# The order of VectorE's work in a ternary FFN: statistics and h_new ahead of the squares

## The diff under test

In VectorE's step the statistics of the next input and h_new move ahead of the squares, so that the squares stand directly before their additions. No instruction is added or taken away.

```diff
                 if s1 and not (isinstance(s1[0], int) and s1[0] == 1):
                     normalise(*s1)
-                if s3:
-
-                    n, p = s3
-                    square_v.begin(dve)
-                    dve.wait_ge(gelu_ready, n * HJ)
-                    reuse(dve, squared, n, 1)
-                    square_v.mark(tt(squares[:], gelu[:, p], gelu[:, p], ALU.mult))
+                if s0 and not (isinstance(s0[0], int) and s0[0] == 1):
+                    ln1_stats(*s0)
                 if s4:
                     n, p = s4
                     dve.wait_ge(r2_ready, n)
...
                         last = stt(h_new[:, p, c, :], down_p[:, c, 0:D], r2[:, c:c + 1], h_b2[:, c, :], ALU.mult, ALU.add)
                     last.then_inc(hn_ready, 1)
-                if s0 and not (isinstance(s0[0], int) and s0[0] == 1):
-                    ln1_stats(*s0)
+                if s3:
+
+                    n, p = s3
+                    square_v.begin(dve)
+                    dve.wait_ge(gelu_ready, n * HJ)
+                    reuse(dve, squared, n, 1)
+                    square_v.mark(tt(squares[:], gelu[:, p], gelu[:, p], ALU.mult))
                 if s3:
 
                     n, p = s3
```

## The program it belongs to

```python
def _L0_ffn_ref(x, ln1_g, ln1_b, W1, b1, ln2_g, ln2_b, W2, b2, sparsity):
    def _layernorm(x, gamma, beta, eps=1e-05):
        mu = jnp.mean(x, axis=-1, keepdims=True)
        var = jnp.mean(jnp.square(x - mu), axis=-1, keepdims=True)
        return (x - mu) * jax.lax.rsqrt(var + eps) * gamma + beta

    def _sparse_ternary_linear(x, W, b, sparsity):
        absW = jnp.abs(W)
        scale = jnp.mean(absW)
        thresh = jnp.quantile(absW, sparsity)
        q = jnp.sign(W) * (absW > thresh).astype(W.dtype)
        return jnp.einsum('bnd,hd->bnh', x, q * scale) + b
    h = _layernorm(x, ln1_g, ln1_b)
    h = _sparse_ternary_linear(h, W1, b1, sparsity)
    h = jax.nn.gelu(h)
    h = _layernorm(h, ln2_g, ln2_b)
    h = _sparse_ternary_linear(h, W2, b2, sparsity)
    return h
...
    h = h + _L0_ffn_ref(_layernorm(h, axis=-1), ...)
```

## Where the time went without the edit

| | |
|---|---|
| time, median of 3 runs | 2991.85 us (2989.03 to 2992.63) |
| the profiled execution: its own time / its span | 2986.6 us / 2984.8 us |
| granted TensorE clock over the span | 0.975 |
| busy over the span: TensorE / VectorE / ScalarE / GpSimd | 92% / 77% / 48% / 56% |
| first and last start of the squares (L1669), 49 of them | 1614.3 / 2083.8 us |
| VectorE's wait at L1657 for the matmuls L1459, 1700 to 2080 us | 82.8 us, 39 times |
| VectorE's wait at L1569 for GpSimd's half of y, 1700 to 2080 us | 31.6 us, 38 times |
| one step: r2 on GpSimd (L1524) | 1811.04, 0.71 us |
| one step: the last addition of squares (L1689) | 1815.89, 0.42 us |
| one step: the matmuls that read its result (L1459) | 1817.84, 0.50 us |

### Profiler output for the unedited kernel

The page is one execution under the profiler, slowest core; times in us unless marked ns, Lnnn a source line. Parts: engine busy times, 40 slices in busy tenths (PEclk is TensorE's granted clock), DMA queues, the critical chain, the costliest instruction groups (busy, mean ns, idle before and its releaser), DMA issues. The chain is left out here.

```text
span 2984.8 us, 80248 instructions
## 1 busy us (share of the span) xinstructions
PE 2744.9 (92%) x27630; PEld 2366.1 (79%) x27630; DVE 2304.6 (77%) x6177; ACT 1441.9 (48%) x3595; POOL 1669.5 (56%) x3503
## 2 busy tenths in 40 slices
PE   5899999999999999999997999998899999999996
PEld 4788888888888888888875888887788888888885
DVE  4888888888888877777765666667777777777775
ACT  2444434444443444444433334333477677677674
POOL 4656656665665656556544666665245545545544
PEclk7999999999999999999988999999899999999997
DMA  4111111111111111111104212121111111111110
GB/s 102 34 47 32 46 35 35 45 35 45 32 46 34 35 46 34 47 32 39 31 9 106 61 58 63 55 63 50 28 37 34 35 34 35 34 34 34 34 34 22
DMA packets 255356, 126.73 MB, mean 42 GB/s; under 512 B 140116, under 2 KB 253524, under 8 KB 255188
## 3 DMA queue, kind: packets, MB, share of 16 engines
q1 hardware_dynamic: 255284, 125.81, 16.4%
HBM read 90.26 MB, written 29.04 MB: 40 GB/s over the span
## 5 line engine op out<-in xcount | busy, mean ns | idle before, releaser
L501 PE MATMUL bank_four<-a_xf_t,a_w_gu 96*128 96x256 f32 x1568 | 372.6, 381 | 0.7 <-ACT a_xf_t L786 0.7
L501 PEld LDWEIGHTS bank_four<-a_xf_t,a_w_gu 96*128 96x128 f32 x1568 | 287.2, 191 | 45.2 <-ACT a_xf_t L786 0.9
L1454 PE MATMUL bank_four<-b_w_centred,b_gelu 128*128 128x193 f32 x1176 | 207.6, 332 | 29.2 <-DVE b_h_new L1677 16.7
L1454 PEld LDWEIGHTS bank_four<-b_w_centred,b_gelu 128*128 128x128 f32 x1176 | 194.0, 191 | 39.8 <-ACT b_gelu L1489 21.0
L559 PE MATMUL bank<-a_w_tok,a_pixels 128*128 128x192 f32 x1176 | 205.2, 332 | 11.8 <-DMA a_pixels<-pixels 9.0
L1489 ACT ACTIVATE b_gelu<-bank,b_b,b_scale 128x256 f32<-128x256 f32 x147 | 72.4, 562 | 290.0 <-PE bank L1429 290.0
L1011 DVE TENSOR_TENSOR a_scores<-bank_four,a_mask 128x384 f32<-128x384 f32 x392 | 189.6, 545 | 24.7 <-PE bank_four L513 24.6
L559 PEld LDWEIGHTS bank<-a_w_tok,a_pixels 128*128 128x128 f32 x1176 | 194.1, 193 | 17.0 <-issue 16.8
L706 ACT ACTIVATE a_up_tanh<-bank_four 128x256 f32<-128x256 f32 x196 | 75.5, 385 | 260.4 <-PE bank_four L501 260.4
L2221 POOL TENSOR_TENSOR c_h_new<-c_o,c_f_hb 128x384 f32<-128x384 f32 x49 | 48.9, 998 | 189.9 <-DVE c_o L2339 189.9
L850 POOL TENSOR_TENSOR a_qk_c<-a_qk_n,a_rows_in 128x192 f32<-128x192 f32 x196 | 117.5, 629 | 62.2 <-DVE a_qk_n L1175 62.2
(11 more groups left out here) (362 smaller groups left out, 8460.8 us busy)
## 6 DMA issues: line engine op xcount, KB each, us to landing
residual<-a_h_new SPq DMA_DIRECT2D x49, 192.0 KB, 2.1
b_h_in<-residual SPq DMA_DIRECT2D x49, 192.0 KB, 2.4
b_h_res<-residual SPq DMA_DIRECT2D x49, 192.0 KB, 2.6
residual<-b_h_new SPq DMA_DIRECT2D x49, 192.0 KB, 2.0
c_h_in<-residual SPq DMA_DIRECT2D x196, 48.0 KB, 2.1
c_h_res<-residual SPq DMA_DIRECT2D x196, 48.0 KB, 2.1
out<-c_h_new SPq DMA_DIRECT2D x196, 48.0 KB, 1.9
a_pixels<-pixels SPq DMA_DIRECT2D x14, 588.0 KB, 4.5
```

The source lines that it names most:

```text
L501: last = pe.matmul(gu_p[j % 2][:, part * N2:(part + 1) * N2], w_gu[:, k, part, j * 128:(j + 1) * 128], xf_t[:, k, :], start=(k == 0), stop ...
L1454: last = pe.matmul(down_p[:, c, :], gelu[:, p, j, c * 128:(c + 1) * 128], w2_c[:, j, :], start=(j == 0), stop=(j == HJ - 1))
```

## A guess before measuring

TensorE was taken to bound the ternary FFN, stopping each step for h_new; removing 0.45 to 0.5 us of stop per step gave 48 x 0.46 = 22 us, and 2992 - 22 = 2970 us, range 2961 to 2984.

## Measured

The kernel now needs 1.0% less time.

| | before | after |
|---|---|---|
| time, median (range), 6 runs each | 2990.52 us (2984.83 to 2995.08) | 2957.78 us (2957.29 to 2969.16) |
| ratio, 95% interval | | 0.9897 [0.9879, 0.9915] |
| the profiled execution: time / span | 2986.6 / 2984.8 us | 2957.3 / 2955.5 us |
| first and last start of the squares | 1614.3 / 2083.8 us | 1617.2 / 2051.5 us |
| that distance over 48: one step of the ternary FFN | 469.5 / 48 = 9.78 us | 434.3 / 48 = 9.05 us |

The kernel is 32.7 us faster, 1.0%. The forecast was 2970 us with a range down to 2961 us: right in its direction, too small by a third.

The account below looks back on a forecast made before the run.

Parts of the forecast that it names:

- TensorE paces this stage: Ternary FFN, 49 couples of tiles at about 9.8 us each: TensorE's matmuls follow one another almost without a gap.
- its one regular stop: TensorE ahead of the second projection (L1454), waiting for the previous couple's h_new: 19.8 us in 38 steps, 0.52 us each.
- those put down to the GELU: Half of the stop at L1454 is listed under the GELU, but that GELU was done a step earlier; h_new causes it.
- The earlier statistics as a side benefit: GpSimd gets the next statistics some 2 us earlier, named only as an addition to the earlier h_new.
- VectorE's 0.8 us wait for GpSimd: VectorE's wait for GpSimd's half of y goes away, giving h_new over 1 us to spare from the second step.
- The size, 0.46 us a step: TensorE loses 0.45 to 0.5 us of stop per ternary FFN step: 48 x 0.46 = 22 us.
- issue time: Some of TensorE's removed stop ahead of L1454 was expected to remain as issue time; no separate size given.
- h_new over a microsecond early: VectorE's h_new, from the second step on, has over 1 us to spare before TensorE's second projection.
- the sum of squares not on the path: The sum ends at about 1816.4 plus 0.1 us; TensorE asks at about 1817.8, or 1817.3 in the shorter step.
- VectorE not the limit: VectorE waited 2.1 us per step at L1657, so it doesn't become the limit.
- The way to the other side: GpSimd's earlier chain and VectorE's squares slow each other, giving about 3002 us; chance of slower 0.04.
- the forecast's 0.7 us stop: If the sum of squares arrives after the last down matmul, TensorE stops there 0.7 us a step.

## Afterwards

### Why the forecast had the direction right and the size and half of the cause wrong

**The main cause.** A circle of waits through VectorE and GpSimd held each of the 49 steps of the ternary FFN at 9.78 us: GpSimd's chain of scales waited for the statistics, which stood behind 1.75 us of squares and behind h_new, and VectorE waited for that chain's y. TensorE's second projection waited for h_new, but h_new was late because VectorE had waited 0.82 us for that y; the circle through TensorE had 0.82 us to spare and was not the limit. It becomes the limit when the statistics move ahead of the squares and h_new stays behind them. The change moves the squares behind both, so it opens the one circle and keeps the other short; what is left is TensorE's own work, 9.05 us a step. With h_new alone moved ahead the kernel took 3019.7 us, with the statistics alone moved 2991.3 us, in the old order with a second PSUM bank, so that TensorE doesn't wait for h_new, 2993.8 us, against 2994.2 us before; with the second bank and the statistics moved, 2963.6 us.

**"TensorE paces this stage", and its one regular stop is the wait for h_new: wrong for the kernel before, right for the kernel after.** The stop was there, and those put down to the GELU were h_new's too, as the forecast said: with a second PSUM bank both kinds are gone. But with the stop so taken away and VectorE's order kept, the kernel took 2993.8 us, ratio 1.0003 [0.9994, 1.0013]. TensorE was held by the others. It paces the stage only after the change, when its rows fill the steps.

**The earlier statistics as a side benefit ("besides"): wrong, they were necessary.** The forecast saw that VectorE's 0.8 us wait for GpSimd would go and drew nothing from it. In the trace of before GpSimd waited 2.96 us for VectorE and VectorE 0.82 us for GpSimd in the same step; two engines that wait for each other, with no idle time between, are a circle, and its length (4.59 + 5.25 = 9.84 us in the step shown) was the step's. By the forecast's reasoning, moving h_new alone should have brought the same gain. It made the kernel 25.5 us slower, as h_new then took its wait for r2 (0.46 us) into that circle ahead of the squares. That the direction came out right is luck in part: the change also opened the circle that the forecast gave no weight.

**The size, 0.46 us a step: this is the term that failed.** The step fell by 0.73 us (9.78 to 9.05, from the first and last start of the squares), and 0.73 x 48 = 35 us where 22 us were forecast. Whichever wait is opened, the gain ends where TensorE's own work begins, so the sum of TensorE's stops is the right thing to add up, but it was read too small. The forecast took the stop from TensorE's matmul rows (0.45 us in the step shown, 0.52 in the mean) and left a part of it standing as issue time. The weight-load rows of the same instruction showed it in full, lines of before not shown so far, 1700 to 2040 us:

```profile
PEld bank_four L1454 <- ACT b_gelu L1489: 14.5, 18, 0.8
...
PEld bank_four L1454 <- DVE b_h_new L1677: 11.6, 17, 0.7
```

(14.5 + 11.6) / 35 = 0.75 us a step, and after the change the loads of L1454 follow those of the transposes without any gap, so that no issue time was left. The starts agree: from the transposes to the loads of L1454 it was 1.11 us before (1812.69 to 1813.80) and 0.38 us after (1807.90 to 1808.28), 0.73 us less. So does another run: with the statistics alone moved these loads waited 0.64 us a step, and that kernel's step was 0.63 us longer than the changed one's. The ends of matmul rows are modelled in the profile, which is the likely reason why the matmul rows show less; no run tests it. With 0.75 x 48 = 36 us the forecast would have stood at 2956 us, 2 us from the result; that close it is by luck, since the whole kernel gained 32.7 us and not 36.

**h_new over a microsecond early, the sum of squares not on the path, VectorE not the limit: all right.** h_new ended at 1807.24 and the loads of L1454 began at 1808.28. The last addition ended at 1810.81 and TensorE asked for its result at 1812.17. VectorE still waited 2.1 us a step for TensorE.

**The way to the other side, GpSimd's chain and the squares slowing each other: half of it happened, and cost nothing.** Groups of GpSimd's rows, 1700 to 2040 us (busy us, then the mean ns of one), before:

```profile
L1536 POOL TENSOR_TENSOR b_r<-b_r,b_mv 128x2 f32<-128x2 f32 x34 | 6.7, 197 | 2.7
```

and after:

```profile
L1535 POOL TENSOR_TENSOR b_r<-b_r 128x2 f32<-128x2 f32 x37 | 45.4, 1227 | 2.9
...
L1536 POOL TENSOR_TENSOR b_r<-b_r,b_mv 128x2 f32<-128x2 f32 x37 | 33.9, 916 | 2.9
```

GpSimd's work of two elements per partition grew from 0.2 us to 1.2 us beside the squares (L1535) and 0.9 us beside their first addition (L1536). The chain from L1533 to the end of y grew from 5.25 to 6.66 us (1806.65 to 1813.31), yet it began earlier by the squares and h_new, and y was still there before VectorE asked for it. The squares themselves kept their 1.75 us, and their sum, ready at 1810.81, came 1.4 us before TensorE asked for it: the forecast's 0.7 us stop there didn't come.

**What the medians show against the step.** Of the 35 us in the stage, 32.7 stand in the medians and 29.3 in the two profiled spans. The first squares start 2.9 us later after the change, so the last ones start 32.3 us earlier. Between the profiles the last h_new comes 33.7 us earlier and the end only 29.3; the next phase took 4.4 us more. By stretches, before:

```profile
2106.00:2113.00 7.00, 6.46 (x47) 5.47 (x50) 4.98 (x10) 3.04 (x6) 0.75 (x2) 0.53 0.16 42
2113.00:2120.00 7.00, 6.87 (x146) 6.39 (x142) 6.76 (x16) 3.23 (x10) 1.47 (x4) 1.00 0.13 32
```

and after:

```profile
2072.00:2079.00 7.00, 6.13 (x36) 5.26 (x36) 5.18 (x10) 2.67 (x6) 0.74 (x2) 0.50 0.17 42
2079.00:2086.00 7.00, 7.00 (x84) 6.40 (x82) 3.97 (x9) 2.78 (x7) 0.73 (x2) 0.50 0.12 29
2086.00:2093.00 7.00, 7.00 (x78) 6.64 (x76) 3.98 (x9) 2.19 (x6) 0.73 (x2) 0.50 0.07 17
```

Between the two phases TensorE has no work for 12 to 14 us. After that its granted clock (third number from the end) was at the lower level, 1.2 GHz, for about 7 us in the profile before and about 21 us in the one after, with TensorE busy for almost all of it, and then back at full. That this is the 4.4 us fits in size. It isn't tied to the change: with h_new alone moved, with the statistics alone moved (a kernel no faster than before) and with the second bank and the statistics the same stretch at the lower clock lasted 20 to 21 us, and with the second bank in the old order about 14 us. From the last h_new to the end these took 897.8, 892.4, 895.9 and 889.6 us, against 888.7 before and 893.1 after. With nearly the same low stretch these times still differ by up to 5 us, so it isn't the only thing in them. What decides how long it lasts stays open; each number is from one execution.

### What to carry to other kernels

When two engines wait for each other in every step, add up the circle from one wait round to the same wait of the next step. If neither has idle time inside its part, it is the limit, however busy a third engine is. Another circle that contains one of these waits has that much to spare: its own stops are a consequence, and taking them away brings nothing. But what it has to spare is also all that may be moved into it. Moving long work that nobody urgently needs behind all the short results that others wait for shortens several circles at once; moving one of them alone can lengthen another. The gain of a removed TensorE stop was read rightly here from the idle time of its weight loads (0.75 us for 0.73), not from that of its matmuls (0.52 us).

### What the runs showed of the hardware that was not expected

Small work on VectorE or GpSimd can be stretched until large work of the other ends. In the step shown after the change:

```profile
1807.69 1.27 POOL L1535 TENSOR_TENSOR b_r<-b_r 128x2 f32<-128x2 f32 x1
...
1813.28 0.99 POOL L1522 TENSOR_TENSOR b_h_b<-b_h_res,b_b 128x384 f32<-128x384 f32 x1
...
1813.53 0.77 DVE L1660 TENSOR_SCALAR b_var<-b_var 128x2 f32<-128x2 f32 x1
```

GpSimd's L1535 ends at 1808.96, just behind the squares (1808.91), and took 0.2 us before the change, when nothing ran beside it on VectorE. VectorE's L1660 ends at 1814.30, just behind GpSimd's h + b2 (1814.27), and took 0.17 us before. VectorE's y (L1569) shows it in the kernel before: 1.18 us beside h + b2 (1810.09 to 1811.09), 0.59 us after the change, when h + b2 was as good as done; the 0.6 us between them stood in the circle that held the step.

The Trainium skill, page "SBUF — State Buffer", section "SBUF: two separate sides", says that VectorE and GpSimd share a pair of ports under an exclusive lock held for the whole instruction, which VectorE takes in a 2-port mode or, against GpSimd work that reads SBUF, with two SBUF inputs. GpSimd's row agrees, beside squares with two SBUF inputs; so does VectorE's L1658, with two SBUF inputs, which took 0.65 us (1804.68 to 1805.33) beside h + b2 (1804.31 to 1805.31) when the statistics alone were moved. VectorE's L1660 and y agree if they ran in a 2-port mode, which no row tells. Two pairs don't show the lock: GpSimd's power L1534 ran from 1806.93 to 1807.62 over the start of the squares at 1807.16, and the squares lasted 1.75 us as always; and in the kernel before L1658 took 0.18 us from 1818.65, though GpSimd's y had been running since 1818.38.
